# A fused modulated-linear, attention and expert kernel on one core: inputs laid out on the host, softmax divided before the value sums, value sums made of accumulating transposes

## The chip, the core and the metric

The kernel runs on one NeuronCore of a Trainium2 chip. Five engines work side by side, each with its own list of instructions in fixed order: TensorE (PE; its weight loads are listed apart as PEld), VectorE (DVE), ScalarE (ACT), GpSimd (POOL), and SyncE (SP), which here only starts DMA transfers. They wait for each other by semaphores. The metric is the device time of one execution in microseconds (us); smaller is better. The profile is one execution recorded by the hardware profiler; times inside it count from the first instruction. TensorE's clock is granted at one of two levels, 1.2 or 2.4 GHz, and the profile gives the granted share of full speed for any stretch.

## The reference

32 sequences of 128 tokens with 128 features pass through two blocks. Cut to what matters:

```
# block 1
y   = clip(modulated_linear(x, cond), -256, 256)
inp = mix * y + (1 - mix) * shift_by_one_token(y)
h   = relu(inp @ W_in.T + b_in)
st  = scan over tokens: st = st * decay + h
x2  = x + st @ W_out.T + b_out
# block 2, attention over the 16 heads of one token (head size 8), q = k = v
kx     = modulated_linear(x2, cond).reshape(B, N, 16, 8)
scores = einsum('bnhd,bnjd->bnhj', kx, kx) / sqrt(8)
A      = softmax(scores, axis=-1)
z      = modulated_linear(einsum('bnhj,bnjd->bnhd', A, kx), cond)
# each token goes to its best of 8 experts (top 1)
out = x2 + prob * (gelu(z @ w1[e] + b1[e]) @ w2[e] + b2[e])
```

All data are 32-bit floats.

## The kernel before

A **setup** loads weights token- or row-major as they come, turns them on TensorE (five 128x128 matrices, three 128x64 matrices, the condition rows), and works out the modulation tables `styles` and `demod`. The **attention stage** takes the sequences in eight groups of four (G = 4, so one group is 512 tokens). It is a software pipeline written out by hand: `step(s, ...)` runs on every engine for s = 0 to 10, and one step holds the head of group s+1 (`do_h`), the recurrence and keys of group s (`do_a`), the softmax of group s-1 (`do_b`), the output projection of group s-2 (`do_c`) and the routing of group s-3 (`do_d`). Steps 3 to 6 are a hardware loop of two steps a turn. What stands in one step of an engine, in what order, is the order of the code; nothing is scheduled behind it. The **expert stage** gathers routed rows back in 39 tiles and runs two small matmul layers on each.

The names that the change touches, in the order of one step:

- `x_in` holds four sequences, tokens on partitions; `head_turn` transposes it on TensorE (L499) into `ps_d`, and ScalarE scales it to `xm` (`head_style`, helper L687). L565 transposes it a second time for the residual of x2.
- DVE: `qk` and `U` (L888, L890, L903; the larger part of `qk` comes from GpSimd, L429) are the scores by head offset; `ypad` (L893) and `inp` (L897) are clip and mix of block 1, with ScalarE's `ymix` between them; `stT` (L871) is the scan; `sc` (L939, L940) is scores minus maximum.
- ScalarE makes the exponentials: `ps_e` (L739 for the lower eight offsets, L741 for the upper eight, in PSUM) and `e3`, the last four offsets once more in SBUF (L742, shown as `e`).
- The weighted values `av`, 4 offsets at a time: VectorE makes three of the four chunks from `ps_e` (`value_products`, L882), GpSimd the fourth from `e3` (L455), and GpSimd also adds that fourth chunk down (L466, L468).
- TensorE adds all of them into one PSUM bank, token-major, with the identity as weights (`value_sums`, L534; two instructions for each 128x512 matmul):

```
for o in offsets:
    last = mm(ps_av[:, :], ident[:, :], av[c][:, o, :], start=c == 0 and o == 0, stop=...)
```

- VectorE divides the sum by the sum of exponentials (`esum` L955, `rinv` L975, `att` L951); TensorE transposes `att` (L499), ScalarE scales it to `attT`, TensorE projects it (L603), ScalarE makes `zT`.

On GpSimd one step is: `x2s` (L445), `av` (L455), `qk` (L429), the two adds (L466, L468), four scatters of routed rows (L476). Its helper `run_steps` and `send` are not touched.

## Time and profile before

| | |
|---|---|
| time, median of 3 runs | 362.98 us (361.15 to 364.98) |
| time of the profiled execution | 362.68 us |
| span of its trace | 360.9 us |
| mean granted TensorE clock | 0.906 |
| PE busy | 277.0 us (77%) |
| DVE busy | 261.5 us (72%) |
| ACT busy | 173.0 us (48%) |
| POOL busy | 208.4 us (58%) |
| setup, up to `styles` | 0 to 10.05 us |
| attention stage, up to the first expert load | to 268.9 us |
| expert stage | 268.9 to 360.9 us |

The time is that of the whole execution; the span runs from the first to the last instruction in its trace, so 1.8 us lie around it. Busy time is a sum over stages with different limits, and an instruction counts as busy also while it is held up inside.

### The profile page before, as it was taken

To read this page: it belongs to the slowest core of one execution; us is meant where nothing else is said; L and a number is where in the kernel's file an instruction comes from. 1 tells how busy PE (TensorE), PEld (TensorE's weight loads), DVE (VectorE), ACT (ScalarE), POOL (GpSimd) and SP (SyncE) were. 2 spreads that over 40 slices of the span, in tenths; PEclk is the share of its full clock that TensorE was granted. 3 is DMA by queue.
4 is the path that set the end of the run, shared out by engine and by line. 5 is a ranking of instruction groups with operands and counts; after the bars stand their busy time and mean duration, and the time that the engine had idled before them with its cause. 6 is when DMAs were issued, how large, how long until landed. Compare 5 with 4: busy or idle time off the path is not lost.

```text
span 360.9 us, 5365 instructions
## 1 busy us (share of the span) xinstructions
PE 277.0 (77%) x1341; PEld 183.8 (51%) x1342; DVE 261.5 (72%) x447; ACT 173.0 (48%) x472; POOL 208.4 (58%) x144
## 2 busy tenths in 40 slices
PE   3473338769779889789888789796509999999980
PEld 3241213334444545344544345353508999999970
DVE  0324599999999899998999999941413767767760
ACT  2525125147255265265293352323215888888850
POOL 3015319739549869869779599963220455455451
PEclk9996596999998999989999989897556999999996
DMA  4790000010000110110100100111152344434410
GB/s 101 257 297 7 0 29 0 2 30 0 0 29 2 45 44 1 60 28 0 59 0 2 59 1 15 44 60 44 66 149 64 93 96 106 100 100 104 101 34 1
DMA packets 24605, 20.10 MB, mean 56 GB/s; under 512 B 4966, under 2 KB 20874, under 8 KB 24592
## 3 DMA queue, kind: packets, MB, share of 16 engines
q1 hardware_dynamic: 19936, 12.72, 13.9%
q0 software_dynamic: 2784, 6.33, 5.1%
q10 hardware_dynamic: 1872, 0.90, 0.9%
q8 instruction: 5, 0.08, 0.1%
q14 instruction: 8, 0.07, 0.1%
HBM read 12.43 MB, written 7.97 MB: 57 GB/s over the span
## 4 chain that ended last, share of the span: by engine, by line
PE 38%; DVE 34%; ACT 10%; issue 8%; POOL 5%; DMA 2%; SPq 1%; ACTq 0%; DVEq 0%; POOLq 0%
PE bank L637 10%; PE bank L644 10%; DVE U L903 8%; PE bank L534 6%; DVE av L882 4%; DVE ypad L893 3%; DVE stT L871 3%; DVE inp L897 3%; PE bank L499 2%; POOL qk L429 2%; DVE mx L918 2%; ACT kxT L687 2%; DVE mx L924 2%; PE bank L590 2%; ACT ymix L727 2%
## 5 line engine op out<-in xcount | busy, mean ns | idle before, releaser
L534 PE MATMUL bank<-av,ident 128*128 128x512 f32 x208 | 100.7, 622 | 0.0
L484 POOL DMA_INDIRECT out_dram<-x2s,oid x39 | 38.3, 983 | 50.5 <-DVE x2s L1016 50.5
L534 PEld LDWEIGHTS bank<-av,ident 128*128 128x128 f32 x208 | 41.4, 203 | 49.6 <-issue 48.9
L429 POOL TENSOR_TENSOR qk<-kext 128x3584 f32<-128x3584 f32 x8 | 62.3, 7793 | 6.0 <-ACT kext L758 5.9
L882 DVE TENSOR_TENSOR av<-ps_e,kext 128x2048 f32<-128x2048 f32 x24 | 54.4, 2266 | 0.8
L476 POOL DMA_INDIRECT expert_rows<-rows,pos x32 | 32.1, 1003 | 22.0 <-DVE pos L971 13.8
L637 PE MATMUL bank<-zt,w1t 128*128 128x128 f32 x312 | 43.2, 284 | 0.7 <-ACT zt L784 0.7
L644 PE MATMUL bank<-w2s,qk 128*128 x312 | 42.8, 280 | 0.8 <-ACT qk L790 0.8
L455 POOL TENSOR_TENSOR av<-e,kext 128x2048 f32<-128x2048 f32 x8 | 30.0, 3750 | 21.3 <-ACT e L742 21.3
L1005 DVE TENSOR_TENSOR qk<-bank,b1t 128x512 f32<-128x512 f32 x39 | 27.0, 691 | 20.0 <-PE bank L637 20.0
L637 PEld LDWEIGHTS bank<-zt,w1t 128*128 128x128 f32 x312 | 39.6, 199 | 1.4 <-ACT zt L784 1.4
L644 PEld LDWEIGHTS bank<-w2s,qk 128*128 128x128 f32 x312 | 37.8, 191 | 1.7 <-issue 0.9
L903 DVE TENSOR_REDUCE U<-qk 128x448 f32<-128x3584 f32 x8 | 31.0, 3873 | 0.1
L445 POOL TENSOR_TENSOR x2s<-x2T,mod_a 128x512 f32<-128x512 f32 x8 | 8.3, 1038 | 31.3 <-ACT x2T L735 31.3
L781 ACT ACTIVATE w1t<-w1s 128x512 f32 x39 | 24.1, 619 | 1.1 <-ACT b1s L800 0.7
L552 PE MATMUL bank<-inp,matsT 128*128 128x512 f32 x16 | 10.7, 756 | 18.1 <-DVE inp L897 18.1
L790 ACT ACTIVATE qk<-qk 128x512 f32<-128x512 f32 x39 | 23.9, 613 | 0.0
L1010 DVE TENSOR_TENSOR inp<-bank,b2t 128x128 f32<-128x128 f32 x39 | 11.4, 292 | 14.5 <-PE bank L644 14.5
L687 ACT ACTIVATE zT<-bank,vec,mod_c 128x128 f32<-128x128 f32 x32 | 12.1, 457 | 19.5 <-PE bank L603 19.5
L466 POOL TENSOR_TENSOR av<-av 128x1024 f32<-128x1024 f32 x8 | 20.0, 2496 | 0.1
L735 ACT ACTIVATE x2T<-bank,vec 128x512 f32<-128x512 f32 x8 | 5.5, 688 | 28.7 <-PE bank L567 28.7
L499 PE MATMUL bank<-ident,kxT 128*128 128x128 f32 x32 | 5.7, 305 | 17.0 <-ACT kxT L687 17.0
(149 smaller groups left out, 490.4 us busy)
## 6 DMA issues: line engine op xcount, KB each, us to landing
rest<-expert_rows SPq DMA_DIRECT2D x39, 65.0 KB, 1.9
zin<-expert_rows SPq DMA_DIRECT2D x39, 64.0 KB
w1s<-in_L_ffn_w_dram SPq DMA_DIRECT2D x1, 2048.0 KB, 9.3
x_in<-in_x_dram SPq DMA_DIRECT2D x7, 256.0 KB, 3.0
expert_rows<-tail SPq DMA_DIRECT2D x5, 129.0 KB, 3.5
out_dram<-x2s,oid POOLq DMA_INDIRECT x39
expert_rows<-tail ACTq DMA_DIRECT2D x4, 129.0 KB, 4.0
b2s<-in_L_ffn_b_dram SPq DMA_DIRECT2D x1, 512.0 KB, 5.0
```

What stands on the lines that cost most here:

```text
L429: return gp.tensor_tensor(dst, q, qo, ALU.mult)
L455: gp.tensor_tensor(av[c][:, :, :].rearrange("p o (kh d) -> p (o kh) d", d=D), ec, vo, ALU.mult).then_inc(s_av3_prod, 1)
L476: gp.indirect_dma_start(rows_dram[:, :], bass.IndirectOffsetOnAxis(ap=pos[1 - u][:, k:k + 1], axis=0), rows[1 - u][:, k, :], None).then_in ...
L484: gp.indirect_dma_start(out_rows, bass.IndirectOffsetOnAxis(ap=oid[u][:, 0:1], axis=0), orow[u], None, bounds_check=T - 1, oob_is_err=Fals ...
L534: last = mm(ps_av[:, :], ident[:, :], av[c][:, o, :], start=c == 0 and o == 0, stop=c == NCH - 2 and o == KQ - 1)
L637: last = mm(ps_h[u][:, k * P:(k + 1) * P], w1t[u][:, k * P:(k + 1) * P], zt[u][:, :], start=True, stop=True)
L644: last = mm(ps_y[u], hg[u][:, k * P:(k + 1) * P], w2s[:, bass.ds(r, 1), k, :].rearrange("p a c -> p (a c)"), start=k == 0, stop=k == FK - 1)
L781: a(w1t[u][:, :], w1s[:, bass.ds(r, 1), :].rearrange("p a f -> p (a f)"), ACT.Copy)
L790: a(hg[u], hb[u], ACT.Gelu).then_inc(s_hg_sb[u], 1)
L882: tt(av[c][:, :, :].rearrange("p o (kh d) -> p (o kh) d", d=D), ec, vo, ALU.mult).then_inc(s_av_sb, 1)
L903: v.reduce_sum(U[:, NLO:NO, :, WRAP:UW], qk[:, NLO:NO, :, :].rearrange("p o k (h d) -> p (o k) h d", d=D), AX).then_inc(s_u_sb, 1)
L1005: tt(hb[u].rearrange("p (k t) -> p k t", k=FK), ps_h[u][:, :].rearrange("p (k t) -> p k t", k=FK), b, ALU.add).then_inc(s_hb_sb, 1)
```

## The change

`kernel()` lays the inputs out on the host before launch: x comes as feature-major groups `xT`, the five matrices transposed and joined with all vectors, the gate, b1 and the two scalars in one array `params` (128 x 690), the condition and its three matrices transposed in `condaff` (64 x 416), w1 and w2 with the partition axis first. The transposes of the setup, of `x_in` (`head_turn`) and of b1 go, with their copies; the residual of x2 becomes one 128x512 matmul. In the softmax VectorE now forms `esum` and `rinv` first, multiplies the last four offsets into `e3` and the other twelve in place in `ps_e`, and makes the three value chunks after that. ScalarE's second exponential for `e3` goes, and VectorE's division `att`. `value_sums` becomes transposes that accumulate, so that the sum arrives feature-major, and ScalarE reads it straight out of the bank to `attT`; the transposes of `att` go.

```diff
-    xg = x.rearrange("(g k) t c -> g t k c", k=G)
+        pars = sb("pars", [P, 5 * P + 8 + NE + NE * FK + 2])
+        caff = sb("caff", [WD, B + 3 * P])
...
-            for j, w in enumerate((cw, w_in, w_out, k_w, o_w)):
-                sp.dma_start(mats[:, j, :], w).then_inc(s_mats_ld, 16)
-            for j, v in enumerate((c_affb, k_affb, o_affb, c_bias, b_in, b_out, k_b, o_b)):
-                sp.dma_start(vec[:, j:j + 1], v.rearrange("(p a) -> p a", a=1)).then_inc(s_vec_ld, 16)
+            sp.dma_start(pars[:, :], params).then_inc(s_par_ld, 16)
...
-            pe.wait_ge(s_mats_ld, 80)
-            transpose4(ps_a, lambda k: mats[:, k, :])
...
+            pe.wait_ge(s_caff_ld, 16)
             for j in range(3):
                 last = mm(ps_c[:, P + j * B:P + (j + 1) * B], affsT[:, j, :], condT[:, :], start=True, stop=True)
...
                 if c == 0 and due(g):
-                    pe.wait_ge(s_att_sb, g)
+                    pe.wait_ge(s_attT_sb, g)
...
                 for o in offsets:
-                    last = mm(ps_av[:, :], ident[:, :], av[c][:, o, :], start=c == 0 and o == 0, stop=c == NCH - 2 and o == KQ - 1)
+                    for k in range(G):
+                        last = mm(ps_av[:, k * P:(k + 1) * P], av[c][:, o, k * P:(k + 1) * P], ident[:, :], is_transpose=True,
+                                  start=c == 0 and o == 0 and k == 0, stop=c == NCH - 2 and o == KQ - 1 and k == G - 1)
...
-                    for k in range(G):
-                        mm(ps_b[:, k * P:(k + 1) * P], x_in[u][:, k, :], ident[:, :], start=k == 0, stop=False)
+                    mm(ps_b[:, :], ident[:, :], x_in[u][:, :], start=True, stop=False)
...
-                if do_h:
-                    head_turn(s + 1, 1 - u)
...
-                if do_c:
-                    pe.wait_ge(s_att_sb, gc + 1)
-                    if due(gc):
-                        pe.wait_ge(s_z_rows, gc)
-                    transpose4(ps_c, lambda k: att[:, k * P:(k + 1) * P]).then_inc(s_at_ps, 1)
...
-            def head_style(g, scales):
+            def head_style(g, u, scales):
 
-                act.wait_ge(s_xT_ps, g + 1)
-                affine4(xm, ps_d, scales, 0.0).then_inc(s_xm_sb, 1)
+                act.wait_ge(x_ld[u], (g - u) * 8 + 16)
+                if due(g):
+                    act.wait_ge(s_y_ps, g)
+                affine4(xm, x_in[u], scales, 0.0).then_inc(s_xm_sb, 1)
...
-                    a(e3[:, :, :, :], sc[:, H - KQ:H, :, :], ACT.Exp, scale=float(D) ** -0.5).then_inc(s_e3_sb, 1)
...
-                    act.wait_ge(s_at_ps, gc + 1)
-                    affine4(attT, ps_c, mod_c[u][:, 0, :], 0.0).then_inc(s_attT_sb, 1)
+                    act.wait_ge(s_av_ps, (gc + 1) * NCH)
+                    affine4(attT, ps_av, mod_c[u][:, 0, :], 0.0).then_inc(s_attT_sb, 1)
...
                 if do_b:
-                    dve.wait_ge(s_elo_sb, gb + 1)
-                    value_products(0)
-                if do_c:
-
-                    dve.wait_ge(s_av_ps, (gc + 1) * NCH)
-                    dve.wait_ge(s_rinv_sb, gc + 1)
-                    tt(att[:, :].rearrange("p (h d) -> p h d", d=D), ps_av[:, :].rearrange("p (h d) -> p h d", d=D),
-                       rinv[:, :].unsqueeze(2).to_broadcast([P, G * H, D]), ALU.mult).then_inc(s_att_sb, 1)
-                if do_b:
                     dve.wait_ge(s_e_sb, gb + 1)
                     v.reduce_sum(heads(esum[:, :]), ps_e[:, :, :, :].rearrange("p o k h -> p k h o"), AX).then_inc(s_esum_sb, 1)
+                if do_b:
+                    dve.wait_ge(s_esum_sb, gb + 1)
+                    v.reciprocal(rinv[:, :], esum[:, :]).then_inc(s_rinv_sb, 1)
+                    dve.wait_ge(s_rinv_sb, gb + 1)
+                    if due(gb):
+                        dve.wait_ge(s_av3_prod, gb)
+                    r = heads(rinv[:, :]).unsqueeze(1)
+                    tt(e3[:, :, :, :], ps_e[:, H - KQ:H, :, :], r.to_broadcast([P, KQ, G, H]), ALU.mult).then_inc(s_e3_sb, 1)
+                    tt(ps_e[:, 0:H - KQ, :, :], ps_e[:, 0:H - KQ, :, :], r.to_broadcast([P, H - KQ, G, H]), ALU.mult).then_inc(s_en_sb, 1)
+                    dve.wait_ge(s_en_sb, gb + 1)
+                    for c in range(NCH - 1):
+                        value_products(c)
...
-                if do_b:
-                    value_products(1)
-                    dve.wait_ge(s_esum_sb, gb + 1)
-                    v.reciprocal(rinv[:, :], esum[:, :]).then_inc(s_rinv_sb, 1)
-                    value_products(2)
```

On VectorE, the softmax part of a loop step stood like this before: the first value chunk right behind `onehot`, and `rinv` between the second and the third (`bank` is a PSUM bank; line numbers are those of each kernel's own file).

```order
L940 TENSOR_TENSOR sc<-U,mx 128x7x64
L943 TENSOR_TENSOR onehot<-score,smin 128x32
L879 ISA
L882 TENSOR_TENSOR av<-ps_e,kext 128x2048
L951 TENSOR_TENSOR att<-bank,rinv 128x512
L955 TENSOR_REDUCE esum<-ps_e 128x64
L958 TENSOR_REDUCE lsum<-le 128x4
```

The same place on VectorE in the changed kernel:

```order
L882 TENSOR_TENSOR sc<-U,mx 128x7x64
L885 TENSOR_TENSOR onehot<-score,smin 128x32
L888 TENSOR_REDUCE esum<-ps_e 128x64
L891 RECIPROCAL rinv<-esum 128x64
L896 TENSOR_TENSOR e<-ps_e,rinv 128x256
L897 TENSOR_TENSOR ps_e<-ps_e,rinv 128x768
L821 ISA
L824 TENSOR_TENSOR av<-ps_e,kext 128x2048
L821 REGISTER_ALU
L824 TENSOR_TENSOR av<-ps_e,kext 128x2048 x2
L903 TENSOR_REDUCE lsum<-le 128x4
```

`e` (that is `e3`, which GpSimd waits for) has moved from ScalarE to VectorE, behind `esum` and `rinv`; `att` is gone, and the three value chunks stand together.

On TensorE, the second half of a loop step before, from the product of the head (`xm`) to that of the mix (`inp`):

```order
L545 MATMUL bank<-xm,matsT 128x512
L499 MATMUL bank<-ident,att 128x128 x4
L528 ISA
L534 MATMUL bank<-av,ident 128x512 x4
L603 MATMUL bank<-attT,matsT 128x512
L528 REGISTER_ALU
L534 MATMUL bank<-av,ident 128x512 x4
L611 MATMUL bank<-gatew,zT 128x8 x4
L499 MATMUL bank<-ident,zT 128x128 x4
L552 MATMUL bank<-inp,matsT 128x512
```

The same place on TensorE in the changed kernel:

```order
L507 MATMUL bank<-xm,pars 128x512
L493 ISA
L500 MATMUL bank<-ident,av 128x128 x16
L557 MATMUL bank<-attT,pars 128x512
L493 REGISTER_ALU
L500 MATMUL bank<-ident,av 128x128 x16
L565 MATMUL bank<-pars,zT 128x8 x4
L475 MATMUL bank<-ident,zT 128x128 x4
L514 MATMUL bank<-inp,pars 128x512
```

The four transposes of `att` are gone, and each run of four 128x512 matmuls has become sixteen 128x128 transposes with the values as weights; the order of the rest is kept.

## Rows read from the trace of the kernel before

**Rows 1.** Busy time by engine in two loop steps; PEclk: granted clock.

```profile
core 0: us, PE busy (x) PEld busy (x) DVE busy (x) ACT busy (x) POOL busy (x), PEclk, DMA share, GB/s
98.10:123.80 25.70, 22.68 (x80) 12.28 (x81) 24.19 (x34) 12.62 (x33) 18.83 (x7) 0.93 0.05 16
123.80:149.50 25.70, 22.04 (x86) 11.91 (x84) 24.44 (x35) 12.73 (x33) 20.97 (x11) 1.00 0.10 31
```

**Rows 2.** Timeline of GpSimd: start, duration, instruction, [idle before <- releaser].

```profile
130.87 3.75 POOL L455 TENSOR_TENSOR av<-e,kext 128x2048 f32<-128x2048 f32 x1 [2.65 <-ACT e L742]
134.78 7.82 POOL L429 TENSOR_TENSOR qk<-kext 128x3584 f32<-128x3584 f32 x1 [0.16 <-ACT kext L758]
142.55 2.54 POOL L466 TENSOR_TENSOR av<-av 128x1024 f32<-128x1024 f32 x1
...
207.94 3.75 POOL L455 TENSOR_TENSOR av<-e,kext 128x2048 f32<-128x2048 f32 x1 [2.55 <-ACT e L742]
```

**Rows 3.** Timeline of VectorE: clip and mix, in the first step and in a loop step.

```profile
18.48 0.75 DVE L897 SCALAR_TENSOR_TENSOR inp<-ypad,scal,ymix 128x512 f32<-128x512 f32 x1 [0.79 <-ACT ymix L727]
...
142.09 0.79 DVE L893 TENSOR_SCALAR ypad<-yaff 128x512 f32<-128x512 f32 x1
...
143.68 1.97 DVE L897 SCALAR_TENSOR_TENSOR inp<-ypad,scal,ymix 128x512 f32<-128x512 f32 x1 [0.79 <-ACT ymix L727]
```

**Rows 4.** Timeline of all engines round the exponentials of the same step.

```profile
129.11 0.62 DVE L940 TENSOR_TENSOR sc<-U,mx 128x448 f32<-128x448 f32 x1
...
129.76 0.60 ACT L741 ACTIVATE ps_e<-sc 128x512 f32<-128x512 f32 x1
...
129.96 2.29 DVE L882 TENSOR_TENSOR av<-ps_e,kext 128x2048 f32<-128x2048 f32 x1
...
130.30 0.40 ACT L742 ACTIVATE e<-sc 128x256 f32<-128x256 f32 x1
...
136.69 1.16 ACT L687 ACTIVATE attT<-bank,mod_c 128x128 f32<-128x128 f32 x4
```

**Rows 5.** Groups of VectorE by shape: busy us, mean ns | idle before.

```profile
L955 DVE TENSOR_REDUCE esum<-ps_e 128x64 f32<-128x1024 f32 x8 | 9.7, 1214 | 0.0
L888 DVE TENSOR_TENSOR qk<-bank,kext 128x1024 f32<-128x1024 f32 x8 | 9.7, 1212 | 7.9 <-ACT kext L758 7.9
...
L951 DVE TENSOR_TENSOR att<-bank,rinv 128x512 f32<-128x512 f32 x8 | 5.4, 681 | 3.5 <-PE bank L534 3.5
...
L975 DVE RECIPROCAL rinv<-esum 128x64 f32<-128x64 f32 x8 | 4.3, 542 | 0.0
```

**Rows 6.** Timeline of the same step, from the state product to the routing score.

```profile
125.18 1.12 PE L567 MATMUL bank<-stT,matsT 128*128 128x512 f32 x2 [0.98 <-DVE stT L871]
...
127.18 1.04 POOL L445 TENSOR_TENSOR x2s<-x2T,mod_a 128x512 f32<-128x512 f32 x1 [0.60 <-ACT x2T L735]
...
127.35 0.91 DVE L927 TENSOR_TENSOR score<-hit,iota_e 128x32 f32<-128x32 f32 x1
```

**Rows 7.** Timeline of TensorE: four transposes, and four value-sum matmuls (eight instructions).

```profile
127.57 0.60 PE L499 MATMUL bank<-ident,x_in 128*128 128x128 f32 x4
...
139.83 3.60 PE L534 MATMUL bank<-av,ident 128*128 128x512 f32 x8
```

**Rows 8.** Timeline of the setup, and one DMA group (KB each, us to landing).

```profile
0.79 0.41 ACTq L678 DMA_DIRECT2D affs<-in_L_cond_affine_w_dram  x1
...
8.53 1.49 PE L515 MATMUL bank<-condT,affsT 64*128 64x32 f32 x6
...
10.05 0.64 ACT L707 ACTIVATE mods<-bank,vec 128x32 f32<-128x32 f32 x3 [1.90 <-PE bank L515]
...
x_in<-in_x_dram ACTq DMA_DIRECT2D x1, 256.0 KB, 3.4
```

**Rows 9.** Chain that ended last, behind the last softmax: start, us, what.

```profile
231.22 5.13 PE bank L534 x8
...
237.21 3.43 PE bank L534 x8
...
241.93 4.29 PE bank L534 x10
```

More of the change, by code:

```diff
@@ L24, in adaln_attn_ffn @@
 def adaln_attn_ffn(
-    nc, x, cond, cw, c_bias, c_affw, c_affb, w_in, b_in, w_out, b_out, decay, mix,
-    k_affw, k_affb, k_w, k_b, o_affw, o_affb, o_w, o_b, gate_w, w1, b1, w2, b2, out,
-):
-    B, L, C = x.shape
-    WD = cond.shape[1]
-    NE, _, F = w1.shape
+    nc, xT, condaff, params, w1, w2, b2, out,
+):
+    B, L, C = out.shape
+    WD = condaff.shape[0]
+    _, NE, F = w1.shape
     H, D = 16, C // 16
@@ L108, in adaln_attn_ffn @@
         b2t = [sb(f"b2t{u}", [P, C]) for u in range(3)]
-        x_in = [sb(f"x_in{p}", [P, G, C]) for p in range(2)]
+        x_in = [sb(f"x_in{p}", [P, GT]) for p in range(2)]
         xm = sb("xm", [P, GT])
@@ L500, in transpose4 @@
                 return last
-            pe.wait_ge(s_consts, 1)
-            pe.wait_ge(s_mats_ld, 80)
-            transpose4(ps_a, lambda k: mats[:, k, :])
-            nc.tensor.transpose(ps_b[:, 0:P], mats[:, 4, :], ident[:, :]).then_inc(s_setT_ps, 1)
-            pe.wait_ge(s_aff_ld, 64)
-            for j in range(3):
-                nc.tensor.transpose(ps_av[0:WD, j * P:(j + 1) * P], affs[:, j, :], ident[:, :])
-            nc.tensor.transpose(ps_c[0:WD, 0:B], condt[:, :], ident[0:B, 0:B]).then_inc(s_aux_ps, 1)
-            pe.wait_ge(x_ld[0], 16)
-            transpose4(ps_d, lambda k: x_in[0][:, k, :]).then_inc(s_xT_ps, 1)
-            pe.wait_ge(s_aux_sb, 1)
+            pe.wait_ge(s_caff_ld, 16)
             for j in range(3):
@@ L676, in _ @@
             a = nc.scalar.activation
-            for j, v in enumerate((c_affw, k_affw, o_affw)):
-                act.dma_start(affs[:, j, :], v).then_inc(s_aff_ld, 16)
-            act.dma_start(condt[:, :], cond).then_inc(s_aff_ld, 16)
-            for j, v in enumerate((decay, mix)):
-                act.dma_start(scal[:, j:j + 1], v.rearrange("(p a) -> p a", a=1).to_broadcast([P, 1])).then_inc(s_scal_ld, 16)
-            act.dma_start(x_in[0][:, :, :], xg[0]).then_inc(x_ld[0], 16)
+            act.dma_start(caff[:, :], condaff).then_inc(s_caff_ld, 16)
+            act.dma_start(x_in[0][:, :], xT[0]).then_inc(x_ld[0], 16)
             act.preload_act_table(ACT.Sqrt)
@@ L709, in _ @@
             act.wait_ge(s_sty_sb, 1)
-            head_style(0, styles[:, 0, 0:G])
+            head_style(0, 0, styles[:, 0, 0:G])
             act.wait_ge(s_var_sb, 1)
@@ L896, in step @@
                     dve.wait_ge(s_y_mix, ga + 1)
-                    v.scalar_tensor_tensor(tiles(inp[:, :]), ypad[:, :, 0:L], scal[:, 2:3], tiles(ymix[:, :]),
+                    v.scalar_tensor_tensor(tiles(inp[:, :]), ypad[:, :, 0:L], rest_mix[:, :], tiles(ymix[:, :]),
                                            ALU.mult, ALU.add).then_inc(s_inp_sb, 1)
@@ L1051 @@
     nc = bacc.Bacc("TRN2", target_bir_lowering=False, num_devices=1)
+    v = {name: np.asarray(a) for name, a in inputs.items()}
+    B, L, C = v["x"].shape
+    G = 4
+    E, F = v["L0_ffn_b1"].shape
+    mats = [v[n].T for n in ("L0_cond_weight", "L0_attn_W_in", "L0_attn_W_out", "L0_cond2_k_w", "L0_cond2_o_w")]
+    vecs = [v[n].reshape(C, 1) for n in ("L0_cond_affine_b", "L0_cond2_k_aff_b", "L0_cond2_o_aff_b", "L0_cond_bias",
+                                         "L0_attn_b_in", "L0_attn_b_out", "L0_cond2_k_b", "L0_cond2_o_b")]
+    b1 = v["L0_ffn_b1"].reshape(E, F // C, C).transpose(2, 0, 1).reshape(C, -1)
+    scal = [np.broadcast_to(v[n].reshape(1, 1), (C, 1)) for n in ("L0_attn_decay", "L0_attn_mix")]
+    affs = [v[n].T for n in ("L0_cond_affine_w", "L0_cond2_k_aff_w", "L0_cond2_o_aff_w")]
+    laid = {
+        "xT": v["x"].reshape(B // G, G, L, C).transpose(0, 3, 1, 2).reshape(B // G, C, G * L),
+        "condaff": np.concatenate([v["cond_512"].T, *affs], 1),
+        "params": np.concatenate([*mats, *vecs, v["L0_ffn_gate_w"], b1, *scal], 1),
+        "w1": v["L0_ffn_w1"].transpose(1, 0, 2),
+        "w2": v["L0_ffn_w2"].reshape(E, F // C, C, C).transpose(2, 0, 1, 3),
+        "b2": v["L0_ffn_b2"],
+    }
     arrays, args = {}, []
-    for name in _INS:
-        a = np.ascontiguousarray(inputs[name])
-        a = a.reshape(a.shape or (1,))
+    for name, a in laid.items():
+        a = np.ascontiguousarray(a)
         arrays[f"in_{name}_dram"] = a
         args.append(nc.dram_tensor(f"in_{name}_dram", a.shape, mybir.dt.from_np(a.dtype), kind="ExternalInput").ap())
-    shape = tuple(inputs['x'].shape)
-    args.append(nc.dram_tensor("out_0_dram", shape, mybir.dt.float32, kind="ExternalOutput").ap())
+    args.append(nc.dram_tensor("out_0_dram", (B, L, C), mybir.dt.float32, kind="ExternalOutput").ap())
     adaln_attn_ffn(nc, *args)
```

90 lines of the change are left out of this document (28 added, 62 removed).

## Prediction

> **What bounds the kernel now.** I read the busy time of the steady steps first, then the timeline of GpSimd, then VectorE beside it. In the loop steps VectorE is busy 24.2 to 24.4 us of 25.7, TensorE 22.0 to 22.7, GpSimd 18.8 to 21.0 [rows 1]. So three engines look nearly full, and busy time alone doesn't say which one closes the loop; the reader should look for waits that are hidden inside long instructions. GpSimd's `av` (L455) starts at 130.87 and, three steps on, at 207.94 [rows 2]: 25.69 us a step. Each time it had been idle (2.65 us in the step shown) until ScalarE's `e` was ready. Then GpSimd works without a pause worth naming: 3.75 us `av`, 7.82 us `qk`, 2.54 us add, which ends at 142.55 + 2.54 = 145.09 [rows 2].
>
> Now VectorE in the same stretch. It reaches `ypad` at 142.09, and that ends at 142.88, 0.28 us behind GpSimd's `qk` (134.78 + 7.82 = 142.60). It starts `inp` at 143.68 and ends at 145.65, 0.56 us behind GpSimd's add; in the first step, with GpSimd idle, the same `inp` took 0.75 us instead of 1.97 [rows 2, 3]. So these two VectorE instructions are held up until the GpSimd instruction beside them ends. That closes a cycle: `e` -> GpSimd `av`, `qk`, add -> `inp` -> the rest of VectorE's step up to `sc` -> exponentials -> `e`. TensorE has one short place in it, the state product (1.12 us), behind which GpSimd makes `x2s` (ends 128.22) and VectorE's `score` is held until 128.26 [rows 6]. Most of TensorE's 22 us is off the cycle.
>
> **The change part by part.** All sums start from the profiled execution, 362.68 us, which is 0.30 us under the median 362.98.
>
> *Softmax order: the one part that lies on the cycle.* Before, `sc` ends at 129.73, the upper exponentials at 130.36, `e` at 130.70, and GpSimd starts 0.17 us after that [rows 2, 4]. Now GpSimd's operand comes from VectorE, which must first have all exponentials (130.36; with the same 0.17 us of hand-over, 130.53), then `esum` 1.21 us, `rinv` 0.54 us [rows 5], then the new `e` pass over 256 elements. The trace has no such pass; VectorE passes that read PSUM took 0.68 us for 512 elements and 1.21 us for 1024 [rows 5], which extends to 0.41 us for 256. Its ends are 0.34 (half of the 512 one) and 0.68 us (all of it); I take 0.41, on the line of both rows. So 131.74, 132.28, 132.69, and GpSimd starts at about 132.86 instead of 130.87: 1.99 us later. It gets back the 0.16 us that it waited for `kext` before `qk` [rows 2], since `kext` doesn't wait for the softmax. Net 1.83 us a step. From the softmax of the first group to that of the eighth there are seven passes round the cycle: **+12.8 us**.
>
> The other new pass, 768 elements in place in `ps_e`, costs about 0.95 us by the same line, and VectorE also loses `att` (0.68 us) [rows 5]. These cost nothing, as the wait for GpSimd covers them: with nothing waiting, VectorE reached `ypad` at 142.09; now the later start (130.53 for 129.96 [rows 4]) adds 0.57, `e` 0.41 and the in-place pass 0.95, `att` takes off 0.68, so it arrives at 143.34, while GpSimd's `qk` ends at 132.86 + 3.75 + 7.82 = 144.43. Were that 1.1 us of cover gone, the excess would count in each step. ScalarE's dropped exponential (0.40 us [rows 4]) only ends a queue that waits for other things.
>
> *Value sums as transposes.* Four value-sum matmuls took 3.60 us, or 0.90 each; four transposes, which replace one of them, took 0.60 [rows 7]. That accumulating transposes take what plain ones take is assumed; at the other end they take 0.90 and nothing is gained. With 13 of these per group and without the transposes of `x_in` and `att` (0.60 each), TensorE sheds about 13 x 0.30 + 1.2 = 5.1 us a step. In the loop that is worth **0**, since the cycle passes through the state product only. The new waits: the first value sum of a group now waits for ScalarE's `attT` (at 136.69 + 1.16 = 137.85 [rows 4]) and for a value chunk that is ready near 136. Queued behind it on TensorE are the other sums, the output projection, the routing logits and the mix product; behind the projection waits ScalarE's `zT`, and behind that `ymix`. The sixteen transposes, the projection and sixteen more need some 6 us from 137.85, and the mix product is wanted only after `inp`, near 147.5. So that is hidden at full clock.
>
> *Clock.* Shedding work makes TensorE idle more, and its clock may fall. In these steps 0.93 and 1.00 were granted, between 1.2 and 2.4 GHz but nearly all at the upper level [rows 1]. If the state product ran at the lower level, its streamed 0.9 us would double, and each step would be 0.9 us longer: 0 to 7 x 0.9 = 6.3 us. I take **+0.9**, one step in seven: TensorE still works densely just ahead of that product, on value sums and the residual.
>
> *Setup.* `styles` starts at 10.05 us, after loads, transposes, copies and the style product (1.49 us) [rows 8]. Now the first loads, issued at 0.8 us, feed the product directly. A 256 KB load landed in 3.4 us [rows 8]; `condaff` has 104 KB, `params` 353 KB, and about 970 KB start together. `styles` can begin at 4.0 at the earliest (half of 3.4 us, then the product), at 7.6 at the latest (two such loads one behind the other). I take 5.0, nearer the early end because the rows are longer and one issue replaces many; what follows `styles` is unchanged. **-5.0 us** (-2.5 to -6.1).
>
> *End of the stage.* Behind the last softmax the loop's cover is gone and the chain runs through TensorE: 5.13 + 3.43 + 4.29 = 12.85 us for 13 value sums [rows 9]. As transposes they take 13 x 0.60 = 7.8, so -5.05. The first of them starts later: its chunk starts 3.7 us later (0.57 + 1.21 + 0.54 + 0.41 + 0.95), while `att` and its transposes (1.3 us) no longer stand between: +2.4. The last group saves its `att` and transposes as well: -1.3. That makes -3.95; for a cold clock after the longer wait I give 1 us back: **-3.0** (-6 if sums pipeline tightly, +4 if all transposes run at the lower clock). The expert stage keeps its instructions: 0.
>
> Sum: 362.7 + 12.8 + 0.9 - 5.0 - 3.0 = **368.4 us**, 1.5% slower. A measurement of this kernel can tell about 1% from no change, that is, 359.4 to 366.6.
>
> **Rivals.** *TensorE falls to the lower clock and becomes the bound.* For it: the sums become 128-column instructions with more idle time between; against it: the stage ran near full clock, and real matmuls remain in each burst. Of 22 us of work about 17 are left; at half clock 34, or 31 if the transposes pipeline better than their group of four shows. The queue is in order, so the step would be 31 to 34 us, 5 to 8 over 25.7: 362.7 - 5 + 7 x (5 to 8) + 2 gives 395 to 416, say 400 us. It decides from about 27.5 us of TensorE time a step. The Trainium skill, "TensorE: Matmul & The Clock Gate", Part 4 (PE-mode transpose), says that the full clock does not engage for transpose mode; by that rule this rival holds, and the sum would be its 400 us instead of 368.4. The trace speaks for it nowhere by itself, since the transposes of before stand among matmuls.
>
> *The delay of `e` is absorbed, and the result is faster.* The place is VectorE's held-up `inp`: if the end of its 1.97 us fell behind GpSimd's add by chance, because VectorE's own work was the bound, then only VectorE's sum counts. It would be 24.4 - 1.2 (the stretch of `inp`) + 0.7 (new passes less `att`) + 0.6 (waiting for the exponentials) + 1.3 (idle) = 25.8 us, no change in the loop, and 362.7 - 5.0 - 3.0 = 354.7 us, 2.3% faster. It decides from the point where GpSimd's chain, shifted by 1.8 us, ends before VectorE gets to `inp`. For it: VectorE's busy share. Against it: GpSimd waited 2.65 us for `e`, so it starts when `e` comes, not when it is free; and the two ends of `ypad` and `inp` follow GpSimd's ends.
>
> **How the numbers follow.** The forecast has 0.74, the cold clock 0.10, the absorbed delay 0.16. Within the forecast: all terms at their good ends (setup -6.1, `e` 0.34, end -6, no cold step) give 363; all at their bad ends (setup -2.5, every state product cold, end 0) 379. Of its 0.74 I put 0.16 under 366.6 and 0.58 above. The absorbed case is faster by over 1% in 0.14 and within it in 0.02. So faster 0.14, same 0.18, slower 0.68. The forecast's own range is 363 to 379; to leave out no more than 2 in 10, the range goes down to 355, in the middle of the absorbed case, and leaves out the other half of that (0.08) and the cold clock (0.10).
>
> **What would show it.** In the changed kernel's timeline GpSimd's fourth-chunk product should start some 3.1 us behind the end of `sc` (1.14 before), its starts should lie 27.5 us apart, and it should wait for VectorE's `e`; `inp` should still end about 0.56 us behind GpSimd's first add. `styles` should start near 5 us. TensorE's busy time in a loop step should drop to about 17 us with the mix product waiting for `inp`. The prediction is wrong if the steps stay at 25.7 us (the cycle isn't what I take it for), if the granted clock in the loop falls to about half (TensorE's time then sets the step), or if `ypad` stops touching the end of `qk`, so that VectorE's passes cost more than estimated.

## The result and the profile after

The changed kernel took 369.02 us in the median (367.59 to 369.84, four runs), the kernel before 363.64 in the same comparison: a ratio of 1.0177, with a 95% interval of 1.0133 to 1.0222. It is slower by about 1.8%; 368.4 us, 1.5% slower, was forecast. Its profiled execution took 369.7 us, with a span of 367.9 (360.9 before) at a mean granted clock of 0.83 (0.906 before).

The page first: TensorE's clock in 40 slices, and the new value sums as a group.

```profile
PEclk9995768698998898896897887869555999999995
...
L500 PE MATMUL bank<-ident,av 128*128 128x128 f32 x416 | 68.7, 330 | 23.7 <-ACT attT L638 13.6
```

One loop step by engine, to set beside [rows 1]:

```profile
core 0: us, PE busy (x) PEld busy (x) DVE busy (x) ACT busy (x) POOL busy (x), PEclk, DMA share, GB/s
...
129.50:157.00 27.50, 19.00 (x97) 13.16 (x96) 25.64 (x36) 12.55 (x32) 21.14 (x12) 0.88 0.09 29
```

TensorE shed 3 us of busy time, GpSimd and ScalarE have nearly what they had, and VectorE has 1.2 us more; the step is 1.8 us longer. GpSimd's timeline says what it waits for (to set beside [rows 2]):

```profile
134.97 3.75 POOL L431 TENSOR_TENSOR av<-e,kext 128x2048 f32<-128x2048 f32 x1 [4.62 <-DVE e L896]
138.68 7.81 POOL L405 TENSOR_TENSOR qk<-kext 128x3584 f32<-128x3584 f32 x1
146.45 2.53 POOL L442 TENSOR_TENSOR av<-av 128x1024 f32<-128x1024 f32 x1
...
217.31 3.76 POOL L431 TENSOR_TENSOR av<-e,kext 128x2048 f32<-128x2048 f32 x1 [4.53 <-DVE e L896]
```

Its starts lie (217.31 - 134.97) / 3 = 27.45 us apart, against 25.69, and before each it is idle for 4.6 us instead of 2.65, now for VectorE's `e`. VectorE in the same step ([rows 3, 4] of before):

```profile
131.25 0.62 DVE L882 TENSOR_TENSOR sc<-U,mx 128x448 f32<-128x448 f32 x1
...
132.53 1.23 DVE L888 TENSOR_REDUCE esum<-ps_e 128x64 f32<-128x1024 f32 x1 [0.57 <-ACT ps_e L687]
133.79 0.55 DVE L891 RECIPROCAL rinv<-esum 128x64 f32<-128x64 f32 x1
134.38 0.42 DVE L896 TENSOR_TENSOR e<-ps_e,rinv 128x256 f32<-128x256 f32 x1
134.72 0.95 DVE L897 TENSOR_TENSOR ps_e<-ps_e,rinv 128x768 f32<-128x768 f32 x1
...
145.77 1.01 DVE L835 TENSOR_SCALAR ypad<-yaff 128x512 f32<-128x512 f32 x1
147.57 1.96 DVE L839 SCALAR_TENSOR_TENSOR inp<-ypad,rest_mix,ymix 128x512 f32<-128x512 f32 x1 [0.79 <-ACT ymix L673]
```

GpSimd starts 134.97 - 131.87 = 3.10 us behind the end of `sc` (1.14 before). `ypad` ends 0.29 us behind GpSimd's `qk`, and `inp` 0.55 us behind its first add, as before.

The setup now starts with the loads and the style product (to set beside [rows 8]):

```profile
0.79 0.55 ACTq L632 DMA_DIRECT2D caff<-in_condaff_dram  x1
...
4.83 1.49 PE L480 MATMUL bank<-caff 64*128 64x32 f32 x6 [4.83 <-DMA caff<-in_condaff_dram]
...
6.35 0.65 ACT L653 ACTIVATE mods<-bank,pars 128x32 f32<-128x32 f32 x3 [3.06 <-PE bank L480]
```

And the end of the stage on TensorE, in place of the chain of [rows 9], with the clock granted in it:

```profile
243.06 3.49 PE L500 MATMUL bank<-ident,av 128*128 128x128 f32 x16 [4.75 <-DVE av L824]
...
247.24 1.91 PE L500 MATMUL bank<-ident,av 128*128 128x128 f32 x16
...
250.39 2.35 PE L500 MATMUL bank<-ident,av 128*128 128x128 f32 x20
...
255.17 1.12 PE L557 MATMUL bank<-attT,pars 128*128 128x512 f32 x2 [1.42 <-ACT attT L638]
```

```profile
243.00:244.80 1.80, 1.74 (x8) 1.74 (x9) 1.80 (x2) 0.00 (x0) 1.72 (x2) 0.50 0.00 0
244.80:246.40 1.60, 1.60 (x11) 1.60 (x10) 1.60 (x2) 0.00 (x0) 1.52 (x2) 0.56 0.00 0
246.40:247.20 0.80, 0.80 (x4) 0.32 (x3) 0.80 (x1) 0.00 (x0) 0.80 (x1) 1.00 0.00 0
```

The value sums end at 252.74, but the last projection does not wait for them: ScalarE's last `attT` waits for `mod_c`, a copy of modulation factors that stands on GpSimd behind four scatters.

```profile
253.73 0.21 POOL L417 COPY mod_c<-mods 128x8 f32<-128x8 f32 x1
```

```profile
253.97 1.14 ACT L638 ACTIVATE attT<-bank,mod_c 128x128 f32<-128x128 f32 x4 [2.67 <-POOL mod_c L417]
```

The 7.0 us between the spans add up by stages (each from one profiled execution before and one after). The end of `sc` in the first group came at 49.71 us instead of 52.81: -3.10. From there to the end of `sc` in the eighth took 187.16 instead of 174.68: +12.48. From there to the last scatter took 32.00 instead of 36.17: -4.17. From the last scatter to the first expert tile took 8.39 instead of 7.10, and the expert stage 90.64 instead of 90.14: +1.8.

### The profile page after: what moved, and what is told of

It reads as the page before. It is cut to its first block, busy times and chain, and to the rows that moved or that the text cites. A ratio compares the mean times of both kernels' runs of the same rounds, so it can differ in the third digit from the quotient of the medians.

```text
span 367.9 us, 5503 instructions
## 1 busy us (share of the span) xinstructions
PE 244.1 (66%) x1427; PEld 189.9 (52%) x1428; DVE 270.8 (74%) x455; ACT 170.6 (46%) x459; POOL 208.5 (57%) x144
## 4 chain that ended last, share of the span: by engine, by line
DVE 46%; PE 26%; issue 10%; ACT 7%; POOL 6%; DMA 3%; SPq 0%; DVEq 0%; POOLq 0%; ACTq 0%
PE bank L592 10%; PE bank L599 10%; DVE av L824 9%; DVE U L845 8%; DVE ypad L835 4%; DVE stT L813 3%; DVE inp L839 3%; DVE esum L888 2%; DVE qk L830 2%; POOL qk L405 2%; DVE mx L860 2%; DVE ps_e L897 2%; DVE mx L866 2%; POOL expert_rows L452 2%; ACT ymix L673 2%
## 5 line engine op out<-in xcount | busy, mean ns | idle before, releaser
L500 PEld LDWEIGHTS bank<-ident,av 128*128 128x128 f32 x416 | 62.5, 174 | 47.1 <-issue 34.5
L500 PE MATMUL bank<-ident,av 128*128 128x128 f32 x416 | 68.7, 330 | 23.7 <-ACT attT L638 13.6
L824 DVE TENSOR_TENSOR av<-ps_e,kext 128x2048 f32<-128x2048 f32 x24 | 53.5, 2285 | 0.7
L514 PE MATMUL bank<-inp,pars 128*128 128x512 f32 x16 | 12.3, 861 | 30.3 <-DVE inp L839 30.3
L638 ACT ACTIVATE zT<-bank,pars,mod_c 128x128 f32<-128x128 f32 x32 | 12.1, 456 | 32.7 <-PE bank L557 32.6
L514 PEld LDWEIGHTS bank<-inp,pars 128*128 128x128 f32 x16 | 3.0, 233 | 34.7 <-DVE inp L839 34.7
L585 PE MATMUL ps_e<-ident,zin 128*128 128x128 f32 x39 | 11.1, 285 | 13.8 <-DMA zin<-expert_rows 13.8
```

What stands on the lines that cost most here:

```text
L500: last = mm(ps_av[:, k * P:(k + 1) * P], av[c][:, o, k * P:(k + 1) * P], ident[:, :], is_transpose=True, start=c == 0 and o == 0 and k == ...
L824: tt(av[c][:, :, :].rearrange("p o (kh d) -> p (o kh) d", d=D), ec, vo, ALU.mult).then_inc(s_av_sb, 1)
```

## Experiments

The theory, **order and lock**: the place of `e` in VectorE's order sets when GpSimd starts, and VectorE's `inp` is held until the GpSimd instruction beside it ends, so each delay of `e` goes round. Rivals: the sum of VectorE's passes sets the step, or the kind of value sum with TensorE's lower clock does. Ratios are to the kernel before in the same comparison, which took 361.7 to 364.4 us.

**The two halves of the change, apart.** `layout` is the changed kernel with the softmax order, the value sums and the division of before; `softmax_only` is the kernel before with the new order and the transposing sums.

```diff
 # layout, against the changed kernel (ScalarE; and att, its transposes and matmul sums back)
+                    a(e3[:, :, :, :], sc[:, H - KQ:H, :, :], ACT.Exp, scale=float(D) ** -0.5).then_inc(s_e3_sb, 1)
-                    tt(e3[:, :, :, :], ps_e[:, H - KQ:H, :, :], r.to_broadcast([P, KQ, G, H]), ALU.mult).then_inc(s_e3_sb, 1)
-                    tt(ps_e[:, 0:H - KQ, :, :], ps_e[:, 0:H - KQ, :, :], r.to_broadcast([P, H - KQ, G, H]), ALU.mult).then_inc(s_en_sb, 1)
```

> The changed kernel with softmax order and value sums put back as before, so the host layout alone. Order theory (GpSimd's fourth chunk waits for e, and e comes late): the loop step is back at 25.7 us, and only the earlier start of the setup is kept (softmax of the first group 3.1 us earlier in the changed kernel): about 3 us under the kernel before, ratio 0.99. If the layout itself cost time in the loop, the step would stay above 26.5 us.

> The kernel before with the new softmax order and the transposing value sums, inputs as before. Order theory: step 27.4 us, 12.5 us lost in seven steps, some 4 us regained behind the last softmax: 8 us over the kernel before, ratio 1.02 to 1.025. If the loss needed the new layout, the step would stay near 25.7 us and the ratio would be about 0.99.

`layout`: 359.42 us, ratio 0.994 (0.991 to 0.997). `softmax_only`: 371.16 us, ratio 1.027 (1.020 to 1.033), a little above the 1.02 to 1.025 expected. GpSimd's starts in `layout`, and then in `softmax_only`:

```profile
127.64 3.75 POOL L434 TENSOR_TENSOR av<-e,kext 128x2048 f32<-128x2048 f32 x1 [2.65 <-ACT e L692]
...
205.04 3.75 POOL L434 TENSOR_TENSOR av<-e,kext 128x2048 f32<-128x2048 f32 x1 [2.56 <-ACT e L692]
```

```profile
137.09 3.76 POOL L455 TENSOR_TENSOR av<-e,kext 128x2048 f32<-128x2048 f32 x1 [4.62 <-DVE e L952]
...
219.45 3.76 POOL L455 TENSOR_TENSOR av<-e,kext 128x2048 f32<-128x2048 f32 x1 [4.53 <-DVE e L952]
```

That is 25.80 and 27.45 us a step. The new layout leaves the loop alone (25.69 before) and gains ahead of it; the softmax part, order and sums together, carries the whole loss.

**Is it the order or the work?** `swap` puts the in-place pass ahead of `e`, the same work in the worse order. `no_inplace` drops that pass: less work, the same order. It leaves three of the four value chunks undivided, so it does not compute the reference.

```diff
 # swap
-                    tt(e3[:, :, :, :], ps_e[:, H - KQ:H, :, :], ...).then_inc(s_e3_sb, 1)
                     tt(ps_e[:, 0:H - KQ, :, :], ps_e[:, 0:H - KQ, :, :], ...).then_inc(s_en_sb, 1)
+                    tt(e3[:, :, :, :], ps_e[:, H - KQ:H, :, :], ...).then_inc(s_e3_sb, 1)
 # no_inplace
-                    tt(ps_e[:, 0:H - KQ, :, :], ps_e[:, 0:H - KQ, :, :], ...).then_inc(s_en_sb, 1)
-                    dve.wait_ge(s_en_sb, gb + 1)
```

> The changed kernel with the two divisions on VectorE exchanged: the in-place pass (0.95 us) first, then e. Same work on every engine. Order theory: GpSimd's fourth chunk starts 4.05 us behind the end of sc instead of 3.10, the step grows by 0.95 us to 28.4, seven times: 6.7 us over the changed kernel, 375 to 377 us. Clock and VectorE-work theories: no change, 368 to 370 us.

> The changed kernel without the in-place division of the twelve offsets in ps_e (0.95 us on VectorE); three of four value chunks are then not divided, which is left out of the computation. Order theory: the wait for GpSimd's qk covers that pass, the step stays at 27.4 us, only the end of the stage gains about 1 us: 1 to 2 us under the changed kernel, ratio 1.01 to 1.015. VectorE-work theory: step 26.5 us, 7 us under the changed kernel, ratio 0.995 to 1.00.

`swap` took 374.13 us (375 to 377 expected), ratio 1.035 (1.029 to 1.041); `no_inplace` 368.22, ratio 1.012 (1.005 to 1.020). GpSimd's starts in `swap`, then in `no_inplace`:

```profile
137.76 3.75 POOL L431 TENSOR_TENSOR av<-e,kext 128x2048 f32<-128x2048 f32 x1 [5.49 <-DVE e L897]
...
222.81 3.76 POOL L431 TENSOR_TENSOR av<-e,kext 128x2048 f32<-128x2048 f32 x1 [5.39 <-DVE e L897]
```

```profile
134.77 3.76 POOL L431 TENSOR_TENSOR av<-e,kext 128x2048 f32<-128x2048 f32 x1 [4.62 <-DVE e L896]
...
217.10 3.77 POOL L431 TENSOR_TENSOR av<-e,kext 128x2048 f32<-128x2048 f32 x1 [4.53 <-DVE e L896]
```

The same work in another order makes a step 0.9 us longer (28.35), which is about the 0.95 us of the pass that came between; 0.95 us less work makes no difference (27.44). So VectorE's sum of work is not what sets the step.

**The kind of value sum.** `matmul_sums` is the changed kernel with the token-major matmuls of before and transposes behind a copy on ScalarE.

```diff
-                        last = mm(ps_av[:, k * P:(k + 1) * P], av[c][:, o, k * P:(k + 1) * P], ident[:, :], is_transpose=True, ...)
+                    last = mm(ps_av[:, :], ident[:, :], av[c][:, o, :], ...)
+                    a(att[:, :], ps_av[:, :], ACT.Copy).then_inc(s_att_sb, 1)
```

> The changed kernel with the value sums as token-major matmuls again (four 128x512 matmuls where sixteen transposes stand), a ScalarE copy of the sum and the transposes of it. Order theory: the granted clock in the loop goes back above 0.9, the step stays at 27.4 us, and the end of the stage loses its 3 to 4 us: 372 to 374 us, ratio 1.025 to 1.035. Clock theory: the step falls towards 25.7 us, 360 to 364 us, ratio under 1.005.

It took 375.64 us (372 to 374 expected), ratio 1.034 (1.026 to 1.041). Its loop step was (217.02 - 134.71) / 3 = 27.44 us, with TensorE busy for 24.5 us of a step instead of 19:

```profile
134.71 3.77 POOL L434 TENSOR_TENSOR av<-e,kext 128x2048 f32<-128x2048 f32 x1 [4.62 <-DVE e L903]
...
217.02 3.76 POOL L434 TENSOR_TENSOR av<-e,kext 128x2048 f32<-128x2048 f32 x1 [4.53 <-DVE e L903]
```

```profile
134.70:162.20 27.50, 24.49 (x74) 12.04 (x73) 25.62 (x35) 13.01 (x35) 21.07 (x11) 0.88 0.08 29
```

So five microseconds of TensorE's work a step are worth nothing in this loop, as the prediction had it, and what the transposing sums save, they save behind it: from the last `sc` to the last scatter this kernel took 37.7 us, the changed one 32.0. That the clock would be above 0.9 with matmul sums was wrong: it was 0.94 in one step and 0.88 in the next four, against 0.81 to 0.88 in the changed kernel.

**Giving `e` back to ScalarE.** `raw_e` lets ScalarE make `e` undivided, as before, and GpSimd divide the added-down chunk; `raw_e_no_inplace` also drops the in-place pass, so that three of the four chunks stay undivided.

```diff
+                    a(e3[:, :, :, :], sc[:, H - KQ:H, :, :], ACT.Exp, scale=float(D) ** -0.5).then_inc(s_e3_sb, 1)
+                    gp.tensor_tensor(a0, a0, rb, ALU.mult).then_inc(s_av3_sb, 1)
-                    tt(e3[:, :, :, :], ps_e[:, H - KQ:H, :, :], ...).then_inc(s_e3_sb, 1)
```

> The changed kernel, but ScalarE makes e again (undivided) and GpSimd multiplies its added-down chunk by rinv, one more GpSimd pass of about 1.5 us behind its adds. Order theory: GpSimd's fourth chunk starts 1.1 us behind the end of sc again; the step falls from 27.45 to between 25.7 us and 26.7 us (the extra pass may push x2s by up to 0.9 us, and the score with it): 357 to 364 us. Clock theory (the lost steps come from TensorE's lower clock) and VectorE-work theory (from the in-place pass): step stays within 0.4 us of 27.45, 366 us or more.

> As the run with raw e and GpSimd's multiplication, and the in-place division left out too (three of four chunks are not divided). In the raw-e run the step stood at 27.0 us although e was early: VectorE reached ypad 0.6 us behind the end of GpSimd's qk and then waited for the add as well. Two-limit theory (e's delay, and behind it VectorE's passes up to ypad): with 0.95 us less VectorE reaches ypad ahead of the end of qk, and the step falls to 25.7 us: 8 to 9 us under the raw-e run, about 355 us, ratio 0.98 to 0.985. Clock theory: the clock is as low as in raw e, so the step stays near 27 us, ratio 1.005 to 1.01.

Both missed. `raw_e` took 364.06 us, ratio 1.009 (1.004 to 1.013), at the upper end of its range and with most steps above the 26.7 us expected; `raw_e_no_inplace` took 362.82, ratio 1.001 (0.998 to 1.003), where about 355 was expected. GpSimd was back at 1.14 us behind `sc`, and the first two steps of `raw_e` were 25.7 and 26.2 us; but the third was 28.2, and the next three 26.9 to 27.1. VectorE and GpSimd there:

```profile
134.23 7.80 POOL L406 TENSOR_TENSOR qk<-kext 128x3584 f32<-128x3584 f32 x1 [0.28 <-ACT kext L712]
141.99 2.36 POOL L443 TENSOR_TENSOR av<-av 128x1024 f32<-128x1024 f32 x1
```

```profile
142.63 2.00 DVE L844 TENSOR_SCALAR ypad<-yaff 128x512 f32<-128x512 f32 x1
145.43 0.89 DVE L848 SCALAR_TENSOR_TENSOR inp<-ypad,rest_mix,ymix 128x512 f32<-128x512 f32 x1 [0.79 <-ACT ymix L679]
```

With an earlier GpSimd, VectorE's new passes are no longer covered: it reaches `ypad` at 142.63, 0.60 us behind the end of `qk`, where the add has just begun, and is held to the add's end. Being 0.6 us late costs the rest of a 2.4 us instruction. Without the in-place pass, `ypad` gets through, and three steps are 25.7 to 26.2 us; but the other three are 27.0 to 28.3, and from the first `sc` to the eighth the loop took 182.9 us where `raw_e` took 182.3. So nothing was gained in the loop, and its mean step of 27.0 us is what the clock theory had. In the long steps `inp` waits 2.6 to 3.6 us for `ymix`, behind a late `zT`. In such a step, ScalarE and then VectorE:

```profile
170.14 1.50 ACT L644 ACTIVATE zT<-bank,pars,mod_c 128x128 f32<-128x128 f32 x4 [4.89 <-PE bank L563]
```

```profile
172.28 1.65 DVE L848 SCALAR_TENSOR_TENSOR inp<-ypad,rest_mix,ymix 128x512 f32<-128x512 f32 x1 [3.61 <-ACT ymix L679]
```

Ahead of that `zT` TensorE's sixteen transposes took 3.64 us and the projection 1.89, at a granted clock of 0.76 over the step. With `e` early, TensorE's chain at the lower clock can thus be the next limit; this is read from the trace here and tested below on another kernel. In the changed kernel `zT` was done 0.98 us before `ymix` could start.

**Loosening the hold itself.** `inp_first` (from `layout`) was to let GpSimd's add wait until `inp` is done, with two of the four scatters moved in front of the next `av`, two value sums on TensorE moved behind the state product, and GpSimd's loop written out.

```diff
                     gp.wait_ge(s_av3_prod, gb + 1)
+                    if do_a:
+                        gp.wait_ge(s_inp_sb, ga + 1)
                     gp.tensor_tensor(a3[:, 0:2, :], a3[:, 0:2, :], a3[:, 2:4, :], ALU.add).then_inc(s_av3_half, 1)
```

> The layout-alone kernel with GpSimd's first add held until VectorE's inp is done, half of the scatters moved behind x2s, and two value sums on TensorE moved behind the state product. If inp's long time is a wait for GpSimd's add, inp takes 0.75 us instead of 1.97 and every step is up to 1.2 us shorter (24.5 us): 352 to 356 us, ratio 0.97 to 0.985. If VectorE's own work closes the loop, inp's end moves but the step stays at 25.7 us, ratio 0.994.

It took 366.6 us, ratio 1.013 (1.009 to 1.016), and tells nothing of the hold: the `inp` beside the add is that of the next group, while the wait named the group whose `inp` had long been done. The add still came first, as GpSimd and VectorE show. The time was lost by the other moves; which of them cost it was not separated, though three `av` in the loop started right behind a scatter, with no wait for `e`.

```profile
141.78 2.55 POOL L454 TENSOR_TENSOR av<-av 128x1024 f32<-128x1024 f32 x1
```

```profile
142.92 1.97 DVE L859 SCALAR_TENSOR_TENSOR inp<-ypad,rest_mix,ymix 128x512 f32<-128x512 f32 x1 [0.79 <-ACT ymix L692]
```

The next edit shortens what `inp` meets: the add as two halves, and the second add left to TensorE. `split_after` has it in the changed kernel, `split_layout` in `layout`.

```diff
-                    gp.tensor_tensor(a3[:, 0:2, :], a3[:, 0:2, :], a3[:, 2:4, :], ALU.add).then_inc(s_av3_half, 1)
-                    gp.wait_ge(s_av3_half, gb + 1)
-                    gp.tensor_tensor(a3[:, 0, :], a3[:, 0, :], a3[:, 1, :], ALU.add).then_inc(s_av3_sb, 1)
+                    gp.tensor_tensor(a3[:, 0, :], a3[:, 0, :], a3[:, 2, :], ALU.add)
+                    gp.tensor_tensor(a3[:, 1, :], a3[:, 1, :], a3[:, 3, :], ALU.add).then_inc(s_av3_sb, 1)
...
-                    offsets = [0]
+                    offsets = [0, 1]
```

> The changed kernel with GpSimd's 1024-element first add of the fourth chunk (2.53 us) written as two adds of 512 elements, its second add left out, and TensorE adding the two halves that are left (four more transposes a group). Theory of order and lock (the held mix input pays the rest of the one GpSimd instruction that it meets): the first short add ends about 1.5 us behind the end of GpSimd's products, where the long one ended 2.5 us behind them, so the mix input ends 1.0 us earlier, the step falls from 27.45 to 26.4-26.6 us, and the time is 361-364 us, a ratio of 1.00 to the kernel before. Rival, hold by work (the mix input waits until GpSimd has done all of both adds, as a queue of two): the mix input ends 3.2-3.6 us behind the products, the step is 27.5-27.9, and the time 369-372.

> The same edit in the kernel that has the new input layout alone. Order and lock: the step falls from 25.8 to 24.8 us, the time from 359.4 to 351-354, a ratio of 0.97-0.98. Rival, TensorE is next (22.5 us of 25.8 busy, and one product of 0.9 us more a step ahead of the state product, which now waits 1.15 us for VectorE): step 25.5-25.9 and 357-361. Rival, hold by work as in the run of the changed kernel: 25.9-26.3, 360-363.

`split_layout` took 356.06 us, ratio 0.979 (0.974 to 0.984), the fastest kernel of this study. Step and ratio are as expected; the time is above the 351 to 354 expected, since the stretch from the last `sc` to the last scatter grew from 35.2 us in `layout` to 37.3. Its GpSimd and VectorE:

```profile
136.21 1.46 POOL L444 TENSOR_TENSOR av<-av 128x512 f32<-128x512 f32 x1
137.63 1.71 POOL L445 TENSOR_TENSOR av<-av 128x512 f32<-128x512 f32 x1
...
198.67 3.75 POOL L433 TENSOR_TENSOR av<-e,kext 128x2048 f32<-128x2048 f32 x1 [2.56 <-ACT e L690]
```

```profile
137.43 0.79 DVE L842 SCALAR_TENSOR_TENSOR inp<-ypad,rest_mix,ymix 128x512 f32<-128x512 f32 x1 [0.88 <-ACT ymix L675]
```

`inp` ends 0.55 us behind the first half and not behind both, and the second half took 1.71 us where one that was not held took 1.26 (`split_after`, below): the hold works both ways and lasts one instruction. With `av` at 74.93 and at 198.67, five steps later, the step is 24.75 us, 1.05 less than in `layout`. TensorE, busy for some 22 us of each, did not become the limit. The Trainium skill, "SBUF — State Buffer", section "SBUF: two separate sides", says that a VectorE instruction with two SBUF inputs, or in a two-port mode, and a GpSimd instruction share a port pair that whichever comes first keeps for its whole instruction while the other stands still; the trace agrees for `inp`, which has two SBUF inputs, with 1.97 us beside the long add in `layout` and 0.79 beside the short one.

`split_after` took 366.45 us, ratio 1.006 (1.003 to 1.010), where 361 to 364 was expected. Three of its steps were 26.1 to 26.5 us, as forecast, and three 27.6 to 27.7. In a long one, GpSimd and VectorE:

```profile
144.66 1.45 POOL L441 TENSOR_TENSOR av<-av 128x512 f32<-128x512 f32 x1
146.08 1.26 POOL L442 TENSOR_TENSOR av<-av 128x512 f32<-128x512 f32 x1
```

```profile
146.65 1.24 DVE L837 SCALAR_TENSOR_TENSOR inp<-ypad,rest_mix,ymix 128x512 f32<-128x512 f32 x1 [1.67 <-ACT ymix L671]
```

`inp` missed the gap between the halves since `ymix` was late, as in `raw_e_no_inplace`: TensorE's first sixteen transposes took 3.65 us there and the projection behind them 1.90, at a granted clock of 0.70 over that step. `split_after_z` puts the projection first.

```diff
-                if do_b:
-                    value_sums(gb, 0)
                 if do_c:
                     pe.wait_ge(s_attT_sb, gc + 1)
                     mm(ps_d[:, :], matsT[:, 4, :], attT[:, :], start=True, stop=True).then_inc(s_z_ps, 1)
+                if do_b:
+                    value_sums(gb, 0)
```

> The run split_after with one move more: TensorE's mix product of the attention (1.9 us at the lower clock, the product from which zT, and behind it ymix, comes) ahead of the sixteen transposes of the first value sum (3.65 us) instead of behind them. In split_after three steps were 26.1-26.5 us, with TensorE's granted clock at 0.75-0.87, and three 27.6-27.7, with 0.70-0.81; in a long one the normalised input waited for ymix until 146.65, 1.95 us after the end of GpSimd's products, and was then held to the end of the second short add. Theory that TensorE's chain to ymix sets the long steps: ymix comes some 3 us earlier, no step waits for it, all steps are 26.1-26.6, and the time is 361.5-364. Rival, the long steps are long by VectorE's own passes (25.0 us busy of 27.7) or by a lower clock elsewhere on the ring: they stay at 27.4-27.7 and the time at 365.5-367.5.

It took 363.46 us, ratio 0.999 (0.996 to 1.002), and every loop step was 26.1 to 26.5 us; the next rows stand three steps apart. So TensorE's chain through `zT` and `ymix` had made the long steps of `split_after`.

```profile
131.77 3.76 POOL L430 TENSOR_TENSOR av<-e,kext 128x2048 f32<-128x2048 f32 x1 [4.52 <-DVE e L894]
...
210.89 3.75 POOL L430 TENSOR_TENSOR av<-e,kext 128x2048 f32<-128x2048 f32 x1 [4.53 <-DVE e L894]
```

The two split kernels still differ by 26.4 - 24.75 = 1.7 us a step, the price of the softmax order (and of the sums that go with it) with a shorter hold.

**Why the style weights land late.** `hold_x` (from `layout`) issues the first two loads of x only when the condition load and the parameters have landed.

```diff
+            act.wait_ge(s_caff_ld, 16)
             act.dma_start(x_in[0][:, :], xT[0]).then_inc(x_ld[0], 16)
...
-            sp.dma_start(x_in[1][:, :], xT[1]).then_inc(x_ld[1], 16)
             sp.wait_ge(s_par_ld, 16)
+            sp.dma_start(x_in[1][:, :], xT[1]).then_inc(x_ld[1], 16)
```

> The kernel with the new input layout alone, its first two loads of x issued only after the load that carries the condition and the style weights has landed. If those two loads of 256 KB are what delays it (it landed 3.99 us after its issue, a smaller one than the parameters, which landed in 3.6), the first style product starts at 3.6-4.2 us instead of 4.76, and the normalised input follows the later x at 7.0-7.6. If the load's own 64 rows or its queue set its time, the product stays at 4.6-4.9.

The style product did not move:

```profile
4.80 1.48 PE L483 MATMUL bank<-caff 64*128 64x32 f32 x6 [4.80 <-DMA caff<-in_condaff_dram]
```

It started at 4.76 us in `layout`. So the loads of x don't delay it (a single run, of 362.91 us; `xm` started at 8.07, later than the 7.0 to 7.6 expected). What else gives a load of 104 KB its 4.0 us, where the parameters (345 KB in the profile's unit) took 3.7 beside it, stays open.

## Why the prediction was right, and where it was off

- **The cycle and the place of `e`: right, and shown.** GpSimd starts 1.96 us later behind `sc` (1.99 forecast), and a step is 27.45 - 25.69 = 1.76 us longer (1.83 forecast). `esum`, `rinv` and `e` took 1.23, 0.55 and 0.42 us (1.21, 0.54, 0.41). `swap` and `no_inplace` tell it from the sum of work, `softmax_only` and `layout` from the new input layout, `matmul_sums` from the kind of value sum, and the split kernels show the hold itself.
- **The in-place pass at nothing: right.** VectorE reached `ypad` at 145.77, 0.72 us ahead of the end of GpSimd's `qk`, where 1.1 was forecast. In `raw_e` that cover is gone, and the late `ypad` costs the rest of the add; dropping the pass there did not shorten the loop, though, as TensorE's chain came next.
- **Value sums worth nothing in the loop: right** (`matmul_sums`). But TensorE's busy time fell to 19.0 us and not to 17, at a clock of 0.81 to 0.88. At that clock its chain stayed hidden with 0.98 us to spare in the step shown: `zT` was done that long before `ymix` could start. Where the hold is shorter (`split_after`), TensorE's chain made three steps longer, and where `e` is earlier (`raw_e_no_inplace`), the trace shows the same wait.
- **Clock: the cost of a slow state product was wrong.** One state product in the loop ran at the lower level, 2.07 us at 99.65, as the one step in seven that was assumed; not behind dense work, though, but behind 2.31 us of idle time. Its step was 27.66 us, 0.2 over the others and not 0.9. The rows of VectorE in that step show why:

```profile
101.81 0.17 DVE L869 TENSOR_TENSOR score<-hit,iota_e 128x32 f32<-128x32 f32 x1
...
102.94 1.46 DVE L882 TENSOR_TENSOR sc<-U,mx 128x448 f32<-128x448 f32 x1
```

In the next four steps `score`, held while `x2s` runs on GpSimd, takes 0.90 to 0.91 us and the second `sc` 0.62; here `x2s` came later, missed `score` and held the second `sc` instead. One hold took the place of the other, so most of the delay was covered. The loop as a whole gave +12.48 where +12.8 and +0.9 were summed.

- **Setup: the step that was mis-sized.** `styles` starts at 6.35 and not at 5.0, because the condition load landed at 4.8 and not near 3.5: -3.7 instead of -5.0. Some of that went again in the first step, where the state product took 1.66 us instead of 1.16; at the first `sc` -3.1 was left. The prediction's late end of 7.6 us was also too early by its own terms: two loads one behind the other land at 7.6, and the product of 1.49 us comes after them.
- **End of the stage: near in size, but the path was another.** It gave -3.2 up to the last projection (-3.0 forecast). The forecast added up 13 value sums on TensorE. In the changed kernel the end runs through VectorE's value chunks, which end at 247.40, the four scatters that wait for `pos` behind them, and `mod_c`; TensorE's sums were done 1.2 us before `attT` could start. So the -3.2 is not the price of transposes against matmuls, and that it came near the sum is luck. On their own the transposes did this: the first sixteen, after a 4.75 us wait, took 3.49 us, at a granted clock of 0.50 to 0.56; the last twenty took 2.35, which is 0.12 us each and less than the 0.15 assumed. The last projection ran at the upper level (1.12 us, 2.09 before), which brings the -4.17 up to the last scatter. The range took 0 as the bad end of this term, where the term itself names +4.
- **Behind the stage: not foreseen.** The last scatter took 5.25 us to land instead of 4.05, and the expert stage 0.5 us more. In the profiled runs of the other kernels that scatter took 4.35 to 5.66, with either softmax, so it isn't put down to the change.

The misses nearly cancel in the sum: +1.9 in the setup, -1.2 in the loop, -1.2 at the end, +1.8 behind it, against a profiled 369.7. That the forecast of 368.4 lies within 0.6 us of the median is therefore partly luck; the sign and the size of the loop's loss are not.

The rival by which TensorE falls to the lower clock for good did not come. The clock rose from 0.50 to 1.00, that is from 1.2 to 2.4 GHz, near the end of sixteen transposes with nothing else on the engine before them but a wait, and stayed at 1.00 for the next thirty-six among a few matmuls. The Trainium skill, "TensorE: Matmul & The Clock Gate", Part 4, has it that the full clock does not engage for transpose mode; these fp32 transposes differ from that, and here the measurement decides. The rival that absorbs the delay falls with the step itself, which grew by 1.76 us where that rival had none, and with `no_inplace`.
